# A token tower with a selective scan: seven slots re-placed, and the broadcast of B rows begun by SyncE

## What was changed

Rows of B after the first three are begun by SyncE (`load_b_row`), at the same steps and under the same wait on GpSimd's products, after the loads of that step's slots. In the first step of a group TensorE's piece of the second slot, which ran between the two turned-back halves and the new transposes, and the next two pieces each run one place later, behind the second, third and fourth transposes. The rest are table entries: four z tiles, three step-size tiles, two z SiLUs, the layer-norm statistics and moments, and the sum that ends the softplus, which moves from eight slots behind its matmul to seven.

```diff
--- before.py
+++ after.py
@@ -43,9 +43,9 @@
 X_SLOT = {4 * (25 + c) + 3: c for c in range(16)}
 XP_SLOT = {4 * (29 + 2 * q) + m: (q, m) for q in range(8) for m in range(4)}
 BCT_SLOT = 4 * 47 + 1
-Z_SLOT = {46: 4, 51: 5, 58: 6, 65: 7, 72: 8, 75: 9, 79: 10, 84: 11, 187: 12, 196: 13, 198: 14, 201: 15,
+Z_SLOT = {46: 4, 51: 5, 58: 6, 65: 7, 72: 8, 75: 9, 79: 10, 86: 11, 187: 12, 192: 13, 199: 14, 202: 15,
           238: 0, 249: 1, 252: 2, 255: 3}
-D_AT = ((32, 35, 38, 41), (90, 95, 100, 105), (167, 172, 177, 182), (206, 211, 217, 222))
+D_AT = ((32, 35, 38, 41), (90, 95, 100, 105), (167, 171, 175, 179), (206, 211, 217, 222))
 D_SLOT = {slot: (g, i) for g in range(4) for i, slot in enumerate(D_AT[g])}
 
 Z_FIRST = {44: 0, 47: 1, 50: 2, 53: 3, 62: 4, 66: 5, 70: 6, 74: 7, 83: 8, 84: 9, 88: 10, 95: 11}
@@ -62,19 +62,19 @@
 A_EXP = {4 * (h + 24) + 1: tp for tp, h in HALVES}
 A_XM = {4 * (h + 26) + 1: tp for tp, h in HALVES}
 A_OUT = {4 * (h + 32): tp for tp, h in HALVES}
-A_ZS = {3: 0, 24: 1, 67: 2, 82: 3, 100: 4, 111: 5, 225: 6, 235: 7}
-A_ZS_FIRST = {58: 0, 67: 1, 76: 2, 84: 3, 100: 4, 111: 5, 225: 6, 235: 7}
+A_ZS = {7: 0, 24: 1, 71: 2, 82: 3, 100: 4, 111: 5, 225: 6, 235: 7}
+A_ZS_FIRST = {58: 0, 71: 1, 76: 2, 84: 3, 100: 4, 111: 5, 225: 6, 235: 7}
 A_TAP = {4 * (27 + c) + 1: c for c in range(16)}
 A_SILU = {4 * (29 + 2 * q) + 2: q for q in range(8)}
 A_SP = {slot + 5: gi for slot, gi in D_SLOT.items()}
 
-V_S = {4 * h + (42, 80)[half]: (tp, half) for tp, h in HALVES for half in range(2)}
-V_M = {4 * (h + 20) + 1: tp for tp, h in HALVES}
+V_S = {4 * h + (49 if tp else 42, 81)[half]: (tp, half) for tp, h in HALVES for half in range(2)}
+V_M = {4 * (h + 20) + 3: tp for tp, h in HALVES}
 V_SC = {4 * (h + 23) + 3: tp for tp, h in HALVES}
 V_CH = {4 * (h + 24) + 3: tp for tp, h in HALVES}
 V_ADD = {4 * h + (109, 126)[half]: (tp, half) for tp, h in HALVES for half in range(2)}
 V_CONV = A_TAP
-V_SUM = {slot + 8: gi for slot, gi in D_SLOT.items()}
+V_SUM = {slot + 7: gi for slot, gi in D_SLOT.items()}
 V_E2, V_NORM, A_NORM, V_SCALE = 24, 4 * 45 + 2, 4 * 46, 4 * 47 + 2
 P_E2, P_NORM = V_E2 + 5, A_NORM + 4
 P_RS = {slot + 4: tp for slot, tp in A_RS.items()}
@@ -440,6 +440,15 @@
                 sp.dma_start(szg[:, :, :], sz_dram[b:b + 1, 4 * g + 2 * pair:4 * g + 2 * pair + 2, :, :]
                               .rearrange("o i p t -> p (o i) t")).then_inc(szg_loaded, 16)
 
+            def load_b_row(b, s):
+
+                S, n, j = STEPS * b + s, s % 16, s % 4
+                if S in (3, STEPS * b):
+                    sp.wait_ge(b_stored, 16 * (b + 1))
+                ge(sp, mul_done, 4 * (S - 3))
+                sp.dma_start(b_row[:, j, :], b_dram[b:b + 1, 0, n * L:(n + 1) * L].to_broadcast([P, L])) \
+                    .then_inc(b_loaded[j], 16)
+
             def load_idx(bn):
 
                 for tb in range(TB):
@@ -476,6 +485,11 @@
                         else:
                             sp.wait_ge(chunk_mm, 16)
                         sp.dma_start(w_ring[:, :, :], w_f[4 * half:4 * half + 4].rearrange("k p c -> p k c")).then_inc(wf_loaded, 16)
+                if s + 3 < STEPS:
+                    if it.scan:
+                        load_b_row(it.b, s + 3)
+                elif it.ahead:
+                    load_b_row(it.b + 1, s + 3 - STEPS)
                 g, n = s // 16, s % 16
                 G = GROUPS * it.b + g
                 if it.ahead2 and s == GATHER_AT - 4:
@@ -992,14 +1006,13 @@
                 if back:
                     for half in range(2):
                         y_back(it, s, half)
-                        fill_at(it, 4 * s + half)
+                        if half == 0:
+                            fill_at(it, 4 * s)
                 for tb in range(TB):
                     if it.scan:
                         states_transposed(it, s, tb)
-                    if not back:
+                    if tb or not back:
                         fill_at(it, 4 * s + tb)
-                    elif tb in (1, 2):
-                        fill_at(it, 4 * s + tb + 1)
 
             def fold(c, k):
 
@@ -1599,11 +1612,6 @@
                         nc.scalar.activation(dA_ps[:, i % 2, :], dt_sb[:, g % 2, i, :], ACT.Exp,
                                              scale=a_sb[:, 4 * g + i, n:n + 1]).then_inc(exp_done, 1)
                     beside(it, 4 * s + i)
-                if s + 3 < STEPS:
-                    if it.scan:
-                        b_broadcast(it.b, s + 3)
-                elif it.ahead:
-                    b_broadcast(it.b + 1, s + 3 - STEPS)
                 if n in (3, 5) and (it.scan if g else it.scan_before):
                     gp, p = (g - 1) % GROUPS, n // 2 - 1
                     by = it.b if g else it.b - 1
```

## What the kernel has to compute

```python
h = _L0_tok_ref(x, probs, E_in, W_out)              # sum over 8 tables, then to 1024
h = h + _L0_attn_ref(_layernorm(h), ...)            # below
h = h + _L0_ffn_ref(_layernorm(h), ...)             # dense 1024x1024 and a routed low-rank part

proj = hidden_states @ in_proj_w                    # split in x and z
xc = silu(conv4(x) + conv_b)
dt_r, Bm, Cm = rmsnorm of the three parts of x_proj_w @ xc
dt = softplus(dt_r @ dt_proj_w.T + dt_bias)
def step(h, inp):                                   # over the 512 tokens
    dA = exp(dt_t[..., None] * A)
    dBx = dt_t[..., None] * B_t[:, None, :] * x_t[..., None]
    h = dA * h + dBx
    y = einsum('bdn,bn->bd', h, C_t)
y = (ys + D_param * xc) * silu(z)
return y @ out_proj_w
```

## Baseline

| what | before |
|---|---|
| median time, three runs | 4560.03 us (4550.03 to 4563.05) |
| profiled execution: time, span | 4558.94 us, 4557.1 us |
| VectorE busy | 4008.3 us, 88% of the span |
| TensorE busy (weight loads beside it) | 3809.6 us, 84% (2160.1 us) |
| GpSimd busy | 3482.8 us, 76% |
| ScalarE busy | 2619.3 us, 57% |
| 300 us to 4300 us, per 500 us: VectorE busy | 459.53 in the first, then 471.59 to 479.98 |
| mean transfer rate; granted TensorE clock | 154 GB/s; 0.935 of full |
| one row of B, from begin to landing | 3.4 us median, 8.3 us longest |
| 2 MB of input weights by SyncE, begin to landing | 9.5 us median, 20.7 us longest |

### One profiled run, no edit

The page is one execution under the profiler, slowest core; times in us unless marked ns, Lnnn a source line. Parts: engine busy times, 40 slices in busy tenths (PEclk is TensorE's granted clock), DMA queues, the critical chain, the costliest instruction groups (busy, mean ns, idle before and its releaser), DMA issues.

```text
span 4557.1 us, 52913 instructions
## 1 busy us (share of the span) xinstructions
PE 3809.6 (84%) x15905; PEld 2160.1 (47%) x15905; DVE 4008.3 (88%) x4832; ACT 2619.3 (57%) x3902; POOL 3482.8 (76%) x2980
## 2 busy tenths in 40 slices
PE   8777668898898888888888988888888888888798
PEld 4444444454444544444444544445444444444444
DVE  2779999999999999999999999999999999999910
ACT  2556656665566665666566655666566656665500
POOL 0677798878897788877898788977898778989800
PEclk9888769999999999999999999999999999999999
DMA  5344235464555445454454545545455544544454
GB/s 174 107 146 138 91 103 170 141 194 135 160 180 159 151 154 171 143 180 140 163 173 147 177 138 165 179 152 165 139 164 158 179 143 147 183 158 157 136 164 145
DMA packets 368174, 702.74 MB, mean 154 GB/s; under 512 B 32289, under 2 KB 138929, under 8 KB 367762
## 3 DMA queue, kind: packets, MB, share of 16 engines
q1 hardware_dynamic: 226160, 434.79, 29.2%
q10 hardware_dynamic: 140194, 260.37, 18.0%
q0 software_dynamic: 1536, 4.20, 0.3%
HBM read 573.13 MB, written 126.10 MB: 153 GB/s over the span
## 4 chain that ended last, share of the span: by engine, by line
DVE 34%; PE 26%; issue 19%; POOL 15%; ACT 4%; DMA 1%; DVEq 1%; ACTq 0%; POOLq 0%; SPq 0%
DVE h_sb L1260 15%; DVE y_acc L1080 11%; POOL dBx L634 10%; PE hT_ps L748 6%; PE f_ps L799 6%; PE f_ps L835 3%; PE m_ps L900 3%; POOL y_acc L567 3%; DVE cz L1143 3%; PE f_ps L730 2%; ACT dA_ps L1599 2%; ACT y_part L1420 1%; PE hT_ps L761 1%; PE f_ps L788 1%; DVE dt_sb L1098 1%
## 5 line engine op out<-in xcount | busy, mean ns | idle before, releaser
L634 POOL TENSOR_TENSOR dBx<-u_sb,b_row 128x512 f32<-128x512 f32 x2048 | 2568.0, 1275 | 451.0 <-DVE h_sb L1260 447.7
L1260 DVE TENSOR_TENSOR_SCAN h_sb<-dA_ps,dBx 128x512 f32<-128x512 f32 x2048 | 2470.6, 1216 | 147.0 <-ACT dA_ps L1599 74.4
L1599 ACT ACTIVATE dA_ps<-dt_sb,a_sb 128x512 f32<-128x512 f32 x2048 | 1405.1, 689 | 985.7 <-DVE h_sb L1260 960.3
L748 PE MATMUL hT_ps<-ident,h_sb 128*128 128x128 f32 x8192 | 1329.6, 290 | 447.3 <-DVE y_acc L1080 398.0
L748 PEld LDWEIGHTS hT_ps<-ident,h_sb 128*128 128x128 f32 x8192 | 997.4, 148 | 1470.6 <-DVE y_acc L1080 595.6
L1080 DVE SCALAR_TENSOR_TENSOR y_acc<-hT_ps,c_now,y_acc 128x512 f32<-128x512 f32 x1472 | 1075.0, 730 | 40.5 <-PE hT_ps L748 39.7
L799 PE MATMUL f_ps<-w_ring,y_ring 128*128 128x512 f32 x2048 | 1050.0, 605 | 0.0
L567 POOL TENSOR_TENSOR y_acc<-y_acc,y_part 128x512 f32<-128x512 f32 x448 | 569.6, 1271 | 186.2 <-ACT y_part L1420 184.9
L835 PE MATMUL f_ps<-w_ring,h2nT 128*128 128x512 f32 x1024 | 549.3, 629 | 25.6 <-DVE res L1132 25.6
L1420 ACT ACTIVATE y_part<-hT_ps,c_now 128x512 f32<-128x512 f32 x448 | 307.2, 686 | 259.9 <-PE hT_ps L748 256.1
L900 PE MATMUL m_ps<-lowT,m_ring 128*128 128x512 f32 x736 | 382.1, 644 | 53.9 <-DVE cz L1146 40.9
(11 more groups left out here) (171 smaller groups left out, 2833.5 us busy)
## 6 DMA issues: line engine op xcount, KB each, us to landing
b_row<-b_rows ACTq DMA_DIRECT2D x512, 256.0 KB, 3.4
w_ring<-w_o SPq DMA_DIRECT2D x256, 512.0 KB, 4.0
y_ring<-y_spill SPq DMA_DIRECT2D x256, 256.0 KB, 4.5
w_ring<-w_f SPq DMA_DIRECT2D x128, 512.0 KB, 4.1
m_ring<-m_in SPq DMA_DIRECT2D x256, 128.0 KB, 4.1
u_sb<-xc_spill SPq DMA_DIRECT2D x32, 1024.0 KB, 8.1
xcg<-xc_spill SPq DMA_DIRECT2D x32, 1024.0 KB, 8.0
silu_z_spill<-z_st ACTq DMA_DIRECT2D x64, 512.0 KB, 3.2
```

Source lines behind the costliest of these rows:

```text
L634: nc.gpsimd.tensor_tensor(dBx[:, (4 * S + i) % NX, :], u_sb[:, g % 2, i, :], b_row[:, s % 4, :], ALU.mult) \
L748: mm = nc.tensor.transpose(hT_ps[:, tb % 2, i * P:(i + 1) * P], h_sb[:, (4 * S + i) % NH, tb * P:(tb + 1) * P], ident[:, :])
L1260: nc.vector.tensor_tensor_scan(h_sb[:, (4 * S + i) % NH, :], dA_ps[:, i % 2, :], dBx[:, (4 * S + i) % NX, :], 0.0, ALU.mult, ALU.add).then ...
L1599: nc.scalar.activation(dA_ps[:, i % 2, :], dt_sb[:, g % 2, i, :], ACT.Exp, scale=a_sb[:, 4 * g + i, n:n + 1]).then_inc(exp_done, 1)
```

## A guess before measuring

VectorE was taken to set the pace, busy about 474 of every 500 us. Terms of 25, 12, 12 and 8 us made 57; with about a quarter coming back, some 42 us were left: 4518 us, range 4485 to 4556.

## Timing with the edit

Run time stayed within half a per cent, down by 0.42%.

The change took the kernel from 4560.27 us to 4541.22 us (medians of 13 runs each), a ratio of 0.9958 with a 95% interval of 0.9950 to 0.9966: faster by 19 us or 0.42%. The forecast was 42 us.

The account below looks back on a forecast made before the run.

Parts of the forecast that it names:

- the 57 us that the forecast added up: VectorE's idle time inside the loop: sum of the waits to be won, 57 us before about a quarter comes back.
- a new order of TensorE's pieces at group boundaries (37): Group boundaries: fill behind the second transpose wins 25 of 33.0 us before first products, 12 of 32.6 us before scans.
- beginning the rows of B on SyncE (12): ScalarE's step: without 512 beginnings of 327 ns, VectorE's wait for the exponential falls by 12 of 69.8 us.
- the step-size sum (8): VectorE's wait for GpSimd's products: falls by 8 of 19.8 us because the step size is summed a slot earlier.
- counted as zero: Slot tables: the moved slots of z, the statistics and the SiLU were taken to win zero.
- the first term: Group boundaries: 25 of the 33.0 us wait before a group's first product taken back by the later fill.
- the second: Steps after a group boundary: 12 of the scan's 32.6 us wait taken back, TensorE being less behind.
- The way to a slower kernel that I named: Rows of B queue behind SyncE's loads: 3 us at each of 31 boundaries, 93 us, giving 4610 us; held unlikely.
- a quarter: Whole loop: about a quarter of the 57 us should come back as other waits, leaving some 42 us.

## Afterwards

### Why the prediction was wrong in size

The kernel became faster, as forecast, but by 19 us where 42 were said, and for another reason than the one given. Of the 57 us that the forecast added up, 49 were for a new order of TensorE's pieces at group boundaries (37) and for beginning the rows of B on SyncE (12); each of these alone is worth nothing clear of the noise. The moved table entries, of which all but the step-size sum (8) were counted as zero, are worth 39 us by themselves. The two other parts on top of them cost 20. That the sign was right was luck as far as those 49 us go.

**The main cause: two SiLU entries.** The prediction counted the moved slots of z, the statistics and the SiLU as zero, without a reason. This step failed. With nothing but two z SiLUs moved from slots 3 and 67 to 7 and 71, the kernel took 4535.18 us against 4563.88 (ratio 0.9943, 0.9924 to 0.9963): some 26 us, against 19 for the whole change, though the two intervals overlap. In the kernel before, table load, SiLU and table load held ScalarE 3.66 us behind slots 3 and 67, and in the step after each the scan waited, 2.27 and 1.22 us in the sequence read; VectorE's wait for the exponential fell from 69.8 to 49.1 us when they were moved, and the one ahead of a group's first products from 33.0 to 24.5, the cause of which is open. Four slots later VectorE has a group's gates and first products to do, which cover it. The prediction named table load and SiLU only as the place where the broadcast delays an exponential, and priced the broadcast there; the rows of ScalarE just ahead of the waits show the table switch itself. The Trainium skill (ScalarE: Activation LUTs, What ACT_TABLE_LOAD costs) gives about 1283 ns for a table load, and a total of about 2.66 us for a switch with the drain behind it. The trace agrees with the first, 1.28 us, and not with the second: the SiLU starts 1.29 us after its load and the exponential 1.29 us after the second one.

**All table entries.** With every moved entry (z tiles, step-size tiles, SiLUs, statistics, step-size sum), but the old order at group boundaries and the rows of B on ScalarE, the kernel took 4516.95 us against 4557.99 (ratio 0.9914, 0.9897 to 0.9930), with the wait for the exponential down to 26.5 us and VectorE's wait for GpSimd's products from 19.8 to 6.3. The latter I had taken at 8 us for the step-size sum one slot earlier; the direction held, the size was 13.5 us, from all the entries together. What the entries other than the two SiLUs win, some 13 us by the ratios, was not divided further.

**The order of the fills.** A fill is a piece of TensorE's other work that runs beside its transposes. I took back 37 us by running it later at group boundaries: 25 ahead of the first product and 12 ahead of scans, because TensorE would be less behind later. This step failed too: the first term was too large and the second has the wrong sign. With the order of the fills changed alone, the kernel took 4555.34 us against 4557.99 (ratio 0.9995, 0.9986 to 1.0005): the wait ahead of the first product fell from 33.0 to 19.1 us and the scan's rose from 32.6 to 42.2. TensorE has the same work before its third and fourth transposes, except for one fill, and the same four fills before the next step's; VectorE soon needs those too. That this is why the wait moved is argued from the order of the code and from the one boundary read. The 25 us went by a boundary with a wait of 3.02 us, one of the longest (33 waits make 33.0 us, and the longest is 3.1), at which TensorE's granted clock was 0.55 to 0.59 during the fill. In the whole change the scan's wait for transposes is 68.5 us.

**The broadcast.** I gave its move from ScalarE to SyncE 12 us of the exponential's wait, and this failed as well. Moved alone it gave a ratio of 1.0003 (0.9993 to 1.0012) and left the wait at 69.2 us: a beginning of 327 ns per step had cost VectorE next to nothing. The way to a slower kernel that I named, GpSimd running dry because rows stand behind SyncE's waits and large loads, does exist, but in the whole change GpSimd waited only four times, 26.5 us in all, with at most 10.4 us at once, and not at 31 boundaries: in the first sequence a row begun at 201.06 us, right behind a 2 MB load begun at 200.63, kept GpSimd idle for 6.76 us, until 210.08. Most of that row's lateness arose before its transfer: SyncE waited 21.8 us for TensorE ahead of the load and began no row between 178.48 and 201.06 us, so the three steps of lead were gone. The Trainium skill (DMA: Bandwidth & Descriptors, Queues, rings and completion order) says that a DMA engine takes the descriptors of one queue in the order of its ring; the trace agrees, with 8.9 us from begin to landing for this row where 3.9 us is the median, and 7.9 us for the load ahead of it. These waits alone did not reach the time: with the broadcast moved alone VectorE ended the first sequence at 703.2 us, against 703.5 in the kernel before.

**What was given back.** I said a quarter. It was 24 of 41 us by the medians, 20 of 39 by the ratios: the moved table entries alone 4516.95 us, with the broadcast by SyncE 4525.63, with the new order of the fills 4530.54, with both 4541.22. That both together cost this is clear of the intervals; the share of each is not. A lower granted clock came with the fills: 0.931 to 0.934 in the runs of the table entries alone, 0.925 to 0.929 with the fills added, while the fills without the table entries left it at 0.935 to 0.939. For the part that repeats in every sequence, the trace of the whole change has two versions side by side. Busy time by sequence, second to sixth (stretch, us, busy us of TensorE, its weight loads, VectorE, ScalarE, GpSimd, granted clock, DMA share, GB/s):

```profile
694.40:1214.60 520.20, 447.89 (x1945) 255.99 (x1944) 500.54 (x605) 327.09 (x487) 435.28 (x371) 0.96 0.51 162
1214.60:1740.10 525.50, 456.66 (x1945) 262.70 (x1944) 500.82 (x605) 327.06 (x487) 435.59 (x371) 0.94 0.50 161
1740.10:2265.80 525.70, 456.84 (x1945) 262.70 (x1944) 500.83 (x605) 327.13 (x487) 435.50 (x371) 0.94 0.51 160
2265.80:2791.10 525.30, 456.40 (x1945) 262.45 (x1944) 500.50 (x605) 327.07 (x487) 435.56 (x371) 0.94 0.50 161
2791.10:3316.70 525.60, 456.63 (x1945) 262.50 (x1944) 500.42 (x605) 327.07 (x487) 435.54 (x371) 0.94 0.51 161
```

The instructions are the same, VectorE, ScalarE and GpSimd work equally long, and the second sequence is 5.1 to 5.5 us shorter, at a granted clock of 0.96 against 0.94. With the table entries alone the same five sequences took 517.2 to 523.0 us, at 0.94 to 0.97. One place where the difference arises is the z tile that was moved to slot 86 (timeline of the same kernel, second sequence and then third):

```profile
861.31 1.93 PE L914 MATMUL m_ps<-lowT,m_ring 128*128 128x512 f32 x4
...
864.24 0.72 DVE L1093 SCALAR_TENSOR_TENSOR y_acc<-hT_ps,c_now,y_acc 128x512 f32<-128x512 f32 x1
...
1382.21 3.41 PE L914 MATMUL m_ps<-lowT,m_ring 128*128 128x512 f32 x4
...
1386.10 0.75 DVE L1093 SCALAR_TENSOR_TENSOR y_acc<-hT_ps,c_now,y_acc 128x512 f32<-128x512 f32 x1 [1.65 <-PE hT_ps L762]
```

At a granted clock of 1.00 (2.4 GHz) the tile takes 1.93 us and the product behind it doesn't wait; at 0.50 (1.2 GHz, 1380 to 1384 us; the clock is back before the tile ends) it takes 3.41 us and VectorE waits 1.65 us. Ahead of the fall TensorE had only short rank-score products and transposes, with idle gaps of 0.72 and 1.25 us between them; the same gaps stand in the second sequence, where the clock did not fall at this place. How much of the 24 us this explains was not isolated, and stays open: no run held the clock. Against the clock as the only cause stands that the table entries with the broadcast on SyncE had some 24 us more at half clock than the entries alone (352 against 328 us between 800 and 4250 us), and ran as long in the executions profiled (4511.87 and 4512.57 us).

### What to carry to other kernels

Before pricing a wait, look at what the engine that ended it was doing just before; here 69.8 us put down to the exponential were partly a table switch just ahead of it, and moving two such switches to where the pacing engine has other work won some 26 us, where the whole change won 19. A piece of work that is moved behind the first consumer still stands ahead of the second: count the work up to each later hand-over, not to the first. And try the parts of a combined change one by one; two that are neutral alone here took back about half of what the third had won. And a transfer that is moved to another engine also waits for whatever that engine waits for: look at the engine's own waits, and not only at the transfers ahead.

### What was not expected

Two parts that are neutral alone, the new order of the fills and the broadcast by SyncE, together cost 24 us (20 by the ratios) on top of the moved table entries, and the pattern of TensorE's half-clock stretches repeated from sequence to sequence, as the four sequences of 525.3 to 525.7 us in the whole change show.

Some small products of VectorE became slower without a change to them. The scaling of the projection (line 1212 before, line 1225 after; count, busy us, mean ns, idle before), before and after:

```profile
L1212 DVE TENSOR_TENSOR bc_sq<-bcn,rms 128x64 f32<-128x64 f32 (+1 forms) x24 | 5.5, 289 | 2.6 <-POOL rms L588 2.6
```

```profile
L1225 DVE TENSOR_TENSOR bc_sq<-bcn,rms 128x64 f32<-128x64 f32 (+1 forms) x24 | 19.4, 862 | 2.6 <-POOL rms L602 2.6
```

After, in the place read, these products ran while GpSimd multiplied without a gap, and before they fell into a pause of GpSimd of 2.17 us. This adds 14 us of busy time, where VectorE's total rose by 9.4 us and its scans, for one, fell from 2470.6 to 2464.3 us. The moved table entries alone do the same to these products (19.5 us). The Trainium skill (SBUF — State Buffer, SBUF: two separate sides) says that VectorE and GpSimd share a pair of ports, which a VectorE instruction with two inputs in SBUF needs against a GpSimd instruction that reads SBUF, and that one of them holds it for a whole instruction while the other is blocked; the times here agree, 1.30 and 1.28 us for two of the products beside GpSimd's 1.25 to 1.44 us, 0.42 and 0.22 without.
